# Clearing the expert sums from GpSimd's queue, an earlier weight load, and a new order of step 0

**Trace summary.** How to read it: one execution, slowest core, us unless ns; L and a number is a source line. 1 busy time by engine, 2 the same in 40 slices (tenths; PEclk the granted TensorE clock), 3 DMA queues, 4 the chain that set the end, 5 groups by cost and what they waited for, 6 DMA issues and landing times.

```text
span 185.8 us, 3180 instructions
## 1 busy us (share of the span) xinstructions
PE 173.1 (93%) x1113; PEld 138.8 (75%) x1113; DVE 134.7 (72%) x324; ACT 132.6 (71%) x221; POOL 62.9 (34%) x70
## 2 busy tenths in 40 slices
PE   6899988599999987999999999999999999999992
PEld 6767453267767756878988899898899888899781
DVE  0775979589749779765499309399995889896675
ACT  2357798838985889599999899469799468071150
POOL 7296007640404028106025404630081150246040
PEclk9999999969999999999999999999999999999999
DMA  5899869998896479398939992699193190042456
GB/s 157 278 417 257 200 93 319 309 371 195 292 242 84 100 277 283 116 290 289 271 58 347 241 145 43 241 312 196 24 300 45 26 252 4 2 55 32 96 163 223
DMA packets 34896, 35.50 MB, mean 191 GB/s; under 512 B 14040, under 2 KB 30912, under 8 KB 34880
## 3 DMA queue, kind: packets, MB, share of 16 engines
q1 hardware_dynamic: 30944, 30.83, 58.3%
q0 software_dynamic: 3072, 4.14, 14.8%
q10 hardware_dynamic: 864, 0.33, 0.9%
HBM read 26.94 MB, written 5.26 MB: 173 GB/s over the span
## 4 chain that ended last, share of the span: by engine, by line
PE 56%; DVE 13%; ACT 11%; DMA 10%; issue 8%; ACTq 1%; SPq 0%; POOL 0%; POOLq 0%; DVEq 0%
PE bank L1309 19%; PE bank L1334 17%; DMA slots<-xn_rows,gather_i 3%; PE bank L1330 3%; PE bank L1364 3%; PE bank L1213 3%; DMA x_sb<-x 2%; DMA w<-moe_rows 2%; DMA moe_rows<-eo,row_i 2%; PE bank L1377 2%; PE bank L1184 2%; DVE hid L881 2%; PE bank L1365 1%; ACT eo L651 1%; DVE mix L1023 1%
## 5 line engine op out<-in xcount | busy, mean ns | idle before, releaser
L1309 PE MATMUL bank<-slots_t,w1s 128*128 128x256 f16 x384 | 44.7, 273 | 2.3 <-ACT hid L631 1.4
L504 POOL DMA_INDIRECT moe_rows<-eo,row_i x16 | 27.3, 1709 | 56.9 <-DVE eo L1068 54.4
L1309 PEld LDWEIGHTS bank<-slots_t,w1s 128*128 128x128 f16 x384 | 37.2, 99 | 9.0 <-issue 2.1
L1334 PE MATMUL bank<-w,hid 128*128 128x256 f32 x192 | 43.1, 380 | 0.0
L631 ACT ACTIVATE hid<-bank,b,fc_back 128x256 f32<-128x256 f32 x64 | 34.5, 575 | 10.5 <-PE bank L1309 7.5
L1334 PEld LDWEIGHTS bank<-w,hid 128*128 128x128 f32 x192 | 35.9, 190 | 4.8
L483 POOL DMA_INDIRECT slots<-xn_rows,gather_i x16 | 20.9, 1307 | 44.5 <-DMA slots_t<-slots 32.6
L987 DVE SCALAR_TENSOR_TENSOR conv<-bank,taps,conv 128x510 f32<-128x510 f32 (+2 forms) x30 | 22.1, 745 | 7.1 <-ACT conv L593 6.3
L972 DVE SCALAR_TENSOR_TENSOR w1s<-w,to_half,w1s 128x2048 f16<-128x2048 f32 x8 | 18.7, 2344 | 2.1 <-ACT w1s L566 2.1
L566 ACT ACTIVATE w1s<-w,to_half 128x2048 f16<-128x2048 f32 x8 | 16.0, 1996 | 4.5 <-DVEq L932 3.6
L1213 PE MATMUL bank<-x_sb,w 128*128 128x512 f16 x60 | 15.2, 404 | 0.6 <-DVE w L1000 0.6
(11 more groups left out here) (203 smaller groups left out, 262.9 us busy)
## 6 DMA issues: line engine op xcount, KB each, us to landing
w<-fc_w SPq DMA_DIRECT2D x16, 1024.0 KB, 6.7
decays<-decay_rows SPq DMA_DIRECT2D x4, 512.0 KB, 6.0
x_sb<-x SPq DMA_DIRECT2D x2, 512.0 KB, 5.7
xn_rows<-xh SPq DMA_DIRECT2D x2, 512.0 KB, 5.1
moe_rows<-eo SPq DMA_DIRECT2D x2, 512.0 KB, 3.6
b<-fc_b SPq DMA_DIRECT2D x8, 128.0 KB, 7.5
w<-x SPq DMA_DIRECT2D x1, 1024.0 KB, 5.6
w<-moe_rows SPq DMA_DIRECT2D x4, 256.0 KB, 3.5
```

Source lines behind the costliest of these rows:

```text
L504: G.indirect_dma_start(out=moe_dram, out_offset=bass.IndirectOffsetOnAxis(ap=row_i[:, h, e:e + 1].bitcast(U32), axis=0), in_=eo[:, u, h, : ...
L1309: last = T.matmul(dst, w1s[:, e % 2, a, k, f * P:(f + 1) * P], slots_t[:, e % 2, b, k, :], start=(k == 0 and (a, b) == PRODUCTS[0]), stop= ...
L1334: last = T.matmul(dst, hid[:, e % 2, f, rows], w2[:, e % 3, f, :], start=(f == 0), stop=(f == FT - 1))
```

**Timings so far.**

| | before |
|---|---|
| time, median of 3 | 186.23 us |
| profiled execution: time, span | 187.56 us, 185.8 us |
| busy: PE, DVE, ACT, POOL | 173.1, 134.7, 132.6, 62.9 us |
| chain that ended last: PE, DVE, ACT, DMA, issue | 56%, 13%, 11%, 10%, 8% |
| clearing `moe_rows`: 2 DMAs of 512 KB | 3.6 us from issue to landing (median) |
| storing the normalised rows: 2 DMAs of 512 KB | 5.1 us |
| a weight load: 1,024 KB | 6.7 us |
| gathering 128 rows | 5.7 us |

**Reference program.**

```python
xn = layernorm(x)
# branch 1: u @ W_in.T -> z, xBC, dt; causal convolution of 4 taps and silu on xBC;
#           chunked state-space scan per head; gate with silu(z); rms norm; @ W_out.T
s = mamba(xn)
# branch 2: top 2 of 8 experts, 256 slots for each; fc1 256 -> 1024, gelu, fc2 1024 -> 256
for s_ in range(2):
    disp = disp.at[idx[:, s_], pos_safe].add(xt * valid[:, None])
h  = gelu(einsum('ecd,edh->ech', disp, fc1_w) + fc1_b[:, None, :])
eo = einsum('ech,ehd->ecd', h, fc2_w) + fc2_b[:, None, :]
y  = sum over the two choices of gate * eo[idx, pos]
out = x + s * silu(y)
```

**Change tried.** Three things move, and no arithmetic changes. The two DMAs that write zeros to `moe_rows` leave SyncE's queue for GpSimd's, behind the splits of the normalised rows and ahead of the gathers. SyncE loads fc2's weights of expert 0 directly behind the first two of fc1, ahead of the stores and transposes of the normalised rows. VectorE computes the first scales before it reads the slot table. In step 0 the scales of expert 2 come before convolution tile 5, tiles 5 to 7 come later on VectorE, and on ScalarE the weights of expert 2 come before the first taps of tiles 5 and 6; the silus of tiles 5 and 6 move to step 2, and the bias rows of expert 2 from step 1 to step 2.

```diff
@@ SyncE
             load_w1(0)
             load_w1(1)
+            load_w2(0)
             for r in range(2):
                 sp.wait_ge(xn_ready[r], HALF)
...
-            sp.wait_ge(zeros_ready, 1)
-            for i in range(TOKENS // (4 * P)):
-                dst = moe_dram[i * 4 * P:(i + 1) * 4 * P, :].rearrange("(p r) c -> p (r c)", p=P)
-                sp.dma_start(dst, zeros).then_inc(moe_cleared, 16)
-            load_w2(0)
             sp.wait_ge(w1_split, 1)
             load_w1(2)
@@ GpSimd
+            for i in range(TOKENS // (4 * P)):
+                dst = moe_dram[i * 4 * P:(i + 1) * 4 * P, :].rearrange("(p r) c -> p (r c)", p=P)
+                G.dma_start(dst, zeros).then_inc(moe_cleared, 16)
             pool.wait_ge(decay_ready, 1)
@@ ScalarE
                 if e == 2:
+                    bias_rows(2)
                     scale_wout()
                 if e == 0:
...
                     bias_rows(0)
-                    first_tap(5)
-                    first_tap(6)
...
                 if e == 0:
+                    first_tap(5)
+                    first_tap(6)
                     conv_silu(0)
                     conv_silu(1)
                     first_tap(7)
-                    for j in range(2, 7):
+                    for j in range(2, 5):
                         conv_silu(j)
...
-                if 1 <= e and e + 1 < E:
+                if 2 <= e and e + 1 < E:
                     bias_rows(e + 1)
                 if e == 2:
                     square_g(0)
-                    for j in range(7, NX):
+                    for j in range(5, NX):
                         conv_silu(j)
@@ VectorE
+            first_scales()
             dve.wait_ge(table_psum, 1)
             V.tensor_copy(table[:, :, :, :], TABLE).then_inc(table_read, 1)
...
-            first_scales()
             split_win()
...
-                if e == 0:
-                    convolve([5])
                 if e + 2 < E:
                     scales(e + 2)
...
-                if e == 0:
-                    convolve([6])
                 if e + 2 < E:
                     low_w1(e + 2)
                 if e == 0:
-                    convolve([7])
+                    convolve([5])
+                    convolve([6])
...
                 expert_rows(e)
                 if e == 0:
-                    convolve([8])
-                    convolve([9])
+                    for j in (7, 8, 9):
+                        convolve([j])
```

**Effect.** The kernel now needs 3.3% more time.

The changed kernel took 192.78 us, the median of 4 runs (191.57 to 194.95), against 186.06 us for the kernel before, measured beside it. The ratio is 1.0333, with a 95% interval of 1.0244 to 1.0422 (one disturbed run is left out of it). The prediction was 183.3 us, faster.

A forecast was written before the change was run, and what follows sets the result against it. TensorE was taken to bound the kernel nearly everywhere, so its gaps are what can be won. Sum: 186.2 - 2.4 (prologue) - 1.5 (step 0) + 1.0 (step 2) = 183.3 us, within 181.7 to 185.6, chance 0.82 faster.

The forecast's parts named there:

- The weights and clears run earlier, so the gather comes sooner: Prologue: fc2's first weights and the clears stop sharing DMA engines with the gather; 2.4 of TensorE's 2.77 us won, scales included.
- the sign that I named for a slower end: Prologue: row stores delayed over 4 us, gather later than before, step 2 giving back 1.8 us: about 187.5 us; slower, chance 0.07.
- The first scales fit into a wait of VectorE: Prologue: the split of the input weights, for which TensorE stood 0.57 us, comes about a microsecond sooner.
- Scales first and silus later: Step 0: ScalarE's 1.78 us wait for expert 2's scales and two silus delayed gelus; about 1.5 of TensorE's 1.80 us won.
- Two silus more on ScalarE in step 2: Step 2: two silus and a copy's issue, about 1.8 us, precede the first output rows' copy; about 1.0 us given back.
- Later steps follow TensorE: Steps after step 2: they follow TensorE; the sum gives them no term of their own.

**Why the prediction was wrong.**

**The main cause.** The two moved transfers, 1 MB of weights in front of the row stores and 1 MB of zeros among them, together pushed the stores of the normalised rows behind the point at which the gather could have started. The second store was issued at 23.11 us instead of 19.85 and landed at 29.53 instead of 24.55; the gather's indices (the row numbers that it reads) were there at 27.9. The gather's issue then began at 30.45 us instead of 28.90, and just there VectorE ran its 2.33 us split of fc1's first weights, under which the issue lasted 3.31 us instead of 1.31. So the second half was issued at 34.06 instead of 30.51, 3.55 us late: about 1.55 by the stores and 2.0 by the stretched issue. The rows then took 6.34 us to land, no less than before the change (6.15): fc2's first weights were out of their way, but being late they came behind the next weights of fc1, issued at 32.81 us, which is the likely reason. TensorE waited 6.76 us for the rows, against 2.20, and got them 3.74 us later. With the weights alone put back the kernel took 186.73 us, with the zeros alone put back 185.69, with both put back 187.24, with both in their new places 192.78. By the ratios to the kernel before (1.0333 against 1.0058 with both put back) the pair of moves cost about 5 us, and neither cost time alone.

**"The weights and clears run earlier, so the gather comes sooner" (2.4 us won).** This step failed; up to the gathered rows TensorE lost 3.74 us. I looked at what left the gather's company and priced what joined the stores' company with 0.4 us. Each transfer alone delayed the issue of the second store by 1.26 (zeros) or 2.00 us (weights), and its landing by about 2.7 us, to 27.3 us; the stores could bear that, because the gather waited for its indices until about 28 us anyway. With both the landing came 5.0 us later, and the slack was only about 3.4 us (24.55 to 28): what was left, 1.55 us, delayed the gather. So the sign that I named for a slower end, stores delayed by over 4 us, did come, and I had no row that made it unlikely. But its price was too low: 187.5 us leaves only about 1 us for the gather (186.2 - 1.5 + 1.8 = 186.5). That a late gather would meet VectorE's split, and then the next weights, was nowhere in the sum. With the split held until both gathers were issued, the stores still late, the issue fell back to 1.37 us, TensorE's wait to 0.73 us, and the time to 189.96 us; that run also put the next weights behind the gather, so it does not say how much each of the two cost. With the zeros back and the weights early, the second half of the gather landed in 3.3 us and the rows cost no wait at all, with the zeros still issued just ahead of it: the mechanism of the gain was real for the weights, moving the zeros was not needed for it, and the change spoiled it by moving both.

**"The first scales fit into a wait of VectorE" (0.57 us of the 2.4).** Right: TensorE's wait for the split of the input weights is gone in the trace. But the earlier scales also put the split of fc1's weights at 30.45 instead of 31.81 us, onto the late gather.

**"Scales first and silus later" in step 0 (1.5 us won).** The size was right, 1.75 us in the two traces, the mechanism only in half: the scales did it alone. Without the moved transfers, and with the silus left in step 0, TensorE's waits of 0.57 and 1.23 us for the gelus shrank to the same 0.21 us, and the new order of the scales gave 184.51 us, 0.9911 of the time before (0.9866 to 0.9956). So moving the silus of tiles 5 and 6 won nothing here, and it cost time in step 2.

**Two silus more on ScalarE in step 2 (1.0 us given back).** The mechanism was right and the size wrong: 2.23 us. TensorE waited 2.00 us for the copy of the first output rows. I counted 1.8 us of new work on ScalarE and let nearly half of it vanish, with no row for that; it had only 0.23 us of idle time ahead of the copy. I also left out the bias rows of expert 2, which the change puts into step 2: they held ScalarE for another 0.8 us (91.89 to 92.69 us). Taking the silus of tiles 5 and 6 and the bias rows of expert 2 out of step 2 again, in a kernel with both transfers in their old places, moved the time from 187.24 to 184.51 us, 2.7 us, and the wait of 1.84 us there went to nothing. No run separates the silus from the bias rows.

**"Later steps follow TensorE".** Right: it was 4.17 us behind when fc1 of expert 4 was done and the span is 4.0 us longer.

**What the two traces do not show.** They are 4.0 us apart, the medians 6.7. The traced run of the kernel before was a long one of its kind (187.56 us), the traced run after the shortest of its kind. The granted clock goes along with that: in later runs of the kernel before, spans of 184.0 to 184.7 us had 0.996 to 1.000 and three of 185.1 to 185.9 us had 0.991, as the traced one; of the changed kernel, spans of 189.8, 190.1 and 192.0 us had 0.982, 0.982 and 0.973. The stretches of the kernel after show where the clock falls (columns: stretch, its length, busy time of PE, PEld, DVE, ACT and POOL, the granted clock, the DMA share, GB/s):

```profile
36.00:38.00 2.00, 0.00 (x0) 0.00 (x0) 0.00 (x0) 0.00 (x0) 1.39 (x2) 0.93 1.01 389
38.00:40.00 2.00, 0.00 (x0) 0.00 (x0) 0.00 (x0) 0.00 (x0) 0.00 (x0) 0.50 1.03 358
40.00:42.00 2.00, 1.56 (x10) 1.14 (x11) 0.49 (x1) 0.00 (x0) 0.00 (x0) 0.50 1.07 352
42.00:44.00 2.00, 2.00 (x6) 0.76 (x5) 1.93 (x4) 0.00 (x0) 1.45 (x2) 0.50 0.16 32
```

While TensorE waits, the clock falls from its higher level (2.4 GHz) to 0.50, the lower one (1.2 GHz), and stays there until past 44 us: the six matmuls of convolution tile 2 took 2.77 us, against 1.46 at full clock in the run with the zeros alone back. The traced run of the kernel before paid nearly the same (2.75 us, clock 0.50 from 38 to 40 us); its shorter runs, by their mean clock, probably did not. The clock does not fall in every execution: a wait of 2.41 us for the rows, with both transfers back, left it at 1.00 (the six matmuls took 1.46 us), and one of 2.43 us, with the silus and bias rows back too, was followed by 0.50 (2.66 us). So it is likely that much of the remaining 2.7 us is clock lost behind the longer wait; the runs with the lowest clock have no trace here, and this stays open. Nor is the median with both transfers back, 187.24 us against an expected 185.5, fully explained: its traced run was the shortest of four (186.15 us, clock 1.000), and the others had a lower clock (0.982 to 0.991).

**What to carry to other kernels.**

A transfer that is moved out of one consumer's way is moved into another's: look up the deadline of every transfer that it now precedes or overlaps, and add up all moves against that one slack, since two harmless moves can miss a deadline together. An issue by GpSimd that slips needs a second look: which VectorE operations run at its new time. Work moved onto an engine just ahead of something that TensorE waits for is best priced at its full length, unless rows show idle time there: here 2.6 us of new work (1.8 and 0.8) cost 2.23 us. The combination that these runs point at, the weights early with the zeros, the silus and the bias rows in their old places, was not run.

**What the runs showed of the hardware.**

In the prologue GpSimd's issue of a gather, 1.0 to 1.4 us otherwise, is held up when it begins under one of VectorE's splits (a scalar_tensor_tensor with two inputs in SBUF), and then ends about 0.9 us after the split. The kernel before had it too, in rows where it cost less:

```profile
30.14 1.54 DVE L1000 SCALAR_TENSOR_TENSOR w<-win,to_half,w 128x1280 f16<-128x1280 f32 x1
30.51 2.08 POOL L483 DMA_INDIRECT slots<-xn_rows,gather_i  x1 [0.30 <-issue]
...
31.81 2.33 DVE L972 SCALAR_TENSOR_TENSOR w1s<-w,to_half,w1s 128x2048 f16<-128x2048 f32 x1
...
32.90 2.13 POOL L483 DMA_INDIRECT slots<-xn_rows,gather_i  x1 [0.30 <-issue]
```

| kernel | issue began | split ran | issue lasted | ended after the split |
|---|---|---|---|---|
| before | 30.51 | 30.14 to 31.68 | 2.08 us | 0.91 us |
| before | 32.90 | 31.81 to 34.14 | 2.13 us | 0.89 us |
| the change | 30.45 | 30.45 to 32.78 | 3.31 us | 0.98 us |
| weights alone back | 31.85 | 30.76 to 33.09 | 2.12 us | 0.88 us |
| split held | 30.01 | 28.87 to 30.42 | 1.37 us | 0.96 us |
| split held | 33.02 | 32.87 to 35.22 | 3.07 us | 0.87 us |
| zeros alone back | 28.89 | 28.88 to 30.43 | 1.23 us | 0.31 us before its end |

An issue that began ahead of the split, at 30.46 us with the split at 30.76 in the kernel with the weights alone back, lasted 1.09 us. The last row is an exception: an issue that began 0.01 us behind a split was not held, and the two kernels with both transfers back show the same; at starts so close the rows do not tell which came first. The Trainium skill, "SBUF — State Buffer", section "Who interferes with whom", says that VectorE and GpSimd share a pair of ports as an exclusive lock, that a VectorE instruction with two inputs in SBUF contends with a GpSimd instruction that reads SBUF, and that the order of issue decides who blocks. For an issue that begins clearly behind a split, the trace agrees: the gather reads its indices from SBUF, and it ends only after the split. The other order it does not show: behind the issue that began first, the split took its usual 2.33 us. Which access of the issue it is that waits, no run here shows.
